# Last cross attention: outputs turned by VectorE in 32x32 blocks instead of by TensorE and ScalarE

**Profiler page.** The page is one execution under the profiler, slowest core; times in us unless marked ns, Lnnn a source line. Parts: engine busy times, 40 slices in busy tenths (PEclk is TensorE's granted clock), DMA queues, the critical chain, the costliest instruction groups (busy, mean ns, idle before and its releaser), DMA issues.

```text
span 404.6 us, 7627 instructions
## 1 busy us (share of the span) xinstructions
PE 348.0 (86%) x2784; PEld 184.6 (46%) x2800; DVE 261.7 (65%) x669; ACT 270.2 (67%) x379; POOL 167.3 (41%) x255
## 2 busy tenths in 40 slices
PE   4083999989899999988999899979889898998786
PEld 2052455644454544544445545443335456545454
DVE  3165367889999898862889788755228481832340
ACT  6792656586454568687766567678889874787342
POOL 6206003212244376767576456558638450202020
PEclk9996899999999999999999999999999999999899
DMA  6455714024121302103301212103102231000001
GB/s 201 129 172 161 257 45 126 12 77 127 42 78 47 114 3 81 37 10 116 90 29 30 93 41 80 19 6 109 23 11 81 60 115 28 26 6 27 2 8 44
DMA packets 36736, 27.94 MB, mean 69 GB/s; under 512 B 12495, under 2 KB 35727, under 8 KB 36444
## 3 DMA queue, kind: packets, MB, share of 16 engines
q1 hardware_dynamic: 36700, 27.47, 22.7%
HBM read 5.53 MB, written 1.05 MB: 16 GB/s over the span
## 4 chain that ended last, share of the span: by engine, by line
PE 58%; ACT 14%; DVE 12%; issue 5%; DMA 4%; POOL 4%; SPq 3%; DVEq 0%; ACTq 0%; POOLq 0%
PE ps_o L851 14%; PE ps_v L797 9%; PE ps_e L823 7%; DVE negm L682 7%; ACT e L584 4%; PE ps_v L884 4%; ACT rot L549 3%; PE ps_e L829 3%; PE ps_e L830 3%; PE ps_v L803 2%; PE ps_e L876 2%; PE ps_e L832 2%; SPq L415 2%; PE ps_v L865 2%; PE ps_e L759 2%
## 5 line engine op out<-in xcount | busy, mean ns | idle before, releaser
L682 DVE TENSOR_REDUCE negm<-ps_v 128x6 f32<-128x462 f32 (+5 forms) x272 | 153.8, 614 | 61.2 <-PE ps_v L797 45.5
L584 ACT ACTIVATE e<-ps_e 77x1024 f32<-77x1024 f32 (+2 forms) x192 | 147.4, 807 | 65.4 <-PE ps_e L823 34.8
L851 PE MATMUL ps_o<-e,v_st 77*32 77x512 f32 (+4 forms) x768 | 81.4, 498 | 1.9 <-ACT e L584 0.6
L509 POOL TENSOR_SCALAR_AFFINE_SELECT e<-e 128x256 f32<-128x256 f32 x128 | 51.1, 409 | 36.9 <-ACT e L584 35.5
L797 PE MATMUL ps_v<-k_flat,q_flat 96*128 96x512 bf16 (+3 forms) x256 | 59.8, 301 | 2.5 <-DMA k_flat<-k 0.8
L823 PE MATMUL ps_e<-q_flat,k_flat 128*128 128x384 bf16 (+3 forms) x240 | 48.6, 295 | 7.3 <-ACT e L584 2.5
L487 POOL TENSOR_TENSOR rstd<-var,minus_half 128x4 f32<-128x4 f32 x16 | 16.7, 1042 | 78.5 <-DVE var L638 78.2
L354 POOL TENSOR_TENSOR rot<-rot,tab 128x512 f32<-128x512 f32 (+1 forms) x28 | 27.6, 1007 | 48.2 <-ACT rot L549 48.1
L803 PE MATMUL ps_v<-causal,ident 128*128 128x128 bf16 (+2 forms) x176 | 43.0, 244 | 0.0
L797 PEld LDWEIGHTS ps_v<-k_flat,q_flat 96*128 96x128 bf16 x256 | 21.9, 97 | 33.8 <-DVE negm L682 18.8
L797 PEld LDWEIGHTS ps_v<-kc_flat,q_flat 96*128 96x128 bf16 x512 | 29.2, 103 | 16.6 <-issue 5.0
(11 more groups left out here) (105 smaller groups left out, 471.3 us busy)
## 6 DMA issues: line engine op xcount, KB each, us to landing
q_flat<-q SPq DMA_DIRECT2D x108, 128.0 KB
k_flat<-k SPq DMA_DIRECT2D x36, 128.0 KB
kc_flat<-kc SPq DMA_DIRECT2D x72, 19.2 KB
w<-in_weights SPq DMA_DIRECT2D x1, 1088.0 KB, 5.0
h_tr<-in_x_t SPq DMA_DIRECT2D x4, 256.0 KB, 3.1
resb<-in_x SPq DMA_DIRECT2D x4, 256.0 KB, 5.3
tab<-in_rope SPq DMA_DIRECT2D x1, 1024.0 KB, 8.1
out<-res SPq DMA_DIRECT2D x4, 256.0 KB, 2.3
```

Of the source, the lines that this page charges most:

```text
L509: pool.affine_select(out=both, in_=both, pattern=[[0, 2], [1, P]], compare_op=ALU.is_ge, fill=0.0, base=0, channel_multiplier=-1).then_inc ...
L584: act.activation(e[0:keys, place % 2, 2 * u:2 * u + 2, 0:cols], ps_e[0:keys, E_AT[at] % E_RING, :, 0:cols], ACT.Exp).then_inc(e_done, 1)
L682: dve.tensor_reduce(negm[n % RING][:, t, h:h + heads], src[:, 0:heads * keys].rearrange("p (h k) -> p h k", h=heads), AX_X, ALU.max, negat ...
L851: ins = pe.matmul(ps_o[32 * j:32 * j + 32, S - cols:S], v_st[n % RING][0:keys, at_v:at_v + 32], e[0:keys, place % 2, j, 0:cols], start=fir ...
```

**Starting point.**

| what | value |
|---|---|
| time, median of 3 runs | 406.52 us (405.43 to 408.57) |
| profiled execution, its own time | 406.29 us |
| its span in the trace | 404.6 us |
| granted TensorE clock, mean | 0.983 |
| PE busy | 348.0 us (86%) |
| DVE busy | 261.7 us (65%) |
| ACT busy | 270.2 us (67%) |
| POOL busy | 167.3 us (41%) |
| chain of waits, by engine | PE 58%, ACT 14%, DVE 12%, issue 5%, DMA 4%, POOL 4% |

**Computes.**

```python
# LAYER 0: cross attention, then a norm behind the sum
probs = e / (jnp.sum(e, axis=-1, keepdims=True) + 1e-09)
attn = jnp.einsum('bhqk,bhkd->bhqd', probs, vh)
out = attn.transpose(0, 2, 1, 3).reshape(B, -1, D) @ Wo.T + bo
x = layernorm(out + x) * ln_g + ln_b
# SELF: h = norm(x), causal attention
x = x + (a @ sa_wo + sa_bo)
# CROSS: the attention that the change is about
h = _ln(x, ln2_g, ln2_b)
q = _apply_rope((h @ ca_wq + ca_bq).reshape(B, L, H, HD) * scale, cos, sin)
k = _apply_rope((y @ ca_wk + ca_bk).reshape(B, 77, H, HD), cos, sin)
v = (y @ ca_wv + ca_bv).reshape(B, 77, H, HD)
a = softmax(einsum('blhd,bmhd->bhlm', q, k)) @ v        # (B, L, 128)
x = x + (a @ ca_wo + ca_bo)
h = _ln(x, ln3_g, ln3_b)
out = x + (gelu(h @ fc1_w + fc1_b) @ fc2_w + fc2_b)
```

**Patch.** For items 8 to 11 ("blockwise") VectorE reads the bank `ps_o` with `transpose`, which transposes each 32x32 block where it stands, so that queries lie on partitions within each block; it takes reciprocals of the sums, multiplies, and turns the blocks back. The two halves (8 heads each) then keep their 16 partitions to a head, with gaps, and go into `hat[n % RING]` and `h_tr[b]`. The product with the output weights takes both halves, so eight matmuls instead of four, against two copies of the weights (`w_spaced`) whose rows are spread over 128 partitions with zeros between: four memsets on POOL and 16 small transfers on SP, four behind the maxima of each of items 1 to 4. The steps "keep" and "norm" of these items use no step of TensorE or ScalarE and no bank of `ps_v`; the step "turn_out" is gone. Apart from that POOL now waits, in every item, until `hat` is written before it adds the next bias row to `res`, and the order of all steps is new.

```diff
--- before.py
+++ after.py
@@ -71,6 +71,8 @@
 
 LAYER0, SELF, CROSS = range(3)
 N_ATT = 3
+BLOCKWISE = (CROSS,)
+SPACED = [(a, half, d) for a in BLOCKWISE for half in range(2) for d in range(HD)]
 ITEMS = N_ATT * B
 RING = 2
 Q_RING = 3
@@ -113,6 +115,11 @@
     return out
 
 
+def blockwise(n):
+
+    return n // B in BLOCKWISE
+
+
 def maxima(n):
     return [("score", n, k) for k in range(len(UNITS[n // B]))] + [("max", n, 0), ("turn_max", n, 0)]
 
@@ -130,7 +137,7 @@
 
 def after(n):
 
-    out = [("turn_out", n, 0), ("sum", n, 0), ("stats", n, 0)]
+    out = ([] if blockwise(n) else [("turn_out", n, 0)]) + [("sum", n, 0), ("stats", n, 0)]
     if n // B == LAYER0:
         out += [("post_norm", n, 0), ("shift", n, 0), ("stats", n, 1)]
     return out + [("hat", n, 0), ("turn_hat", n, 0)]
@@ -182,15 +189,14 @@
 
 
 TAKES = (
-    "pppppppppvMpMMMMvMppMMMMMMpMpMpppMMMAAMAMMApAAAMMApAMMMAAMAMAMAAMppMAAMMppcAMcAcApMpMMAAAccAAMcMMAcA"
...
+    "ppppppppMpMppMMMvpMMpMMMMMMMvppppMMAMAMppMAAAAAAAMMMAAAAMMMAAMpMAMMMcvpMpMcAcpAMMcAccAApAMAMAMAcMMAp"
...
 )
 
 
@@ -206,12 +212,18 @@
 ORDER = order()
 
 
+def v_bank(kind, n):
+
+    return kind in V_UNITS and not (kind == "norm" and blockwise(n))
+
+
 def running(units):
 
     at, out = 0, []
-    for kind, *_ in ORDER:
+    for kind, n, _ in ORDER:
         out.append(at)
-        at += units.get(kind, 0)
+        if units is not V_UNITS or v_bank(kind, n):
+            at += units.get(kind, 0)
     return out
 
 
@@ -251,6 +263,7 @@
 
 
         w = sb("w", [P, N_W, P])
+        w_spaced = [several(2, f"w_spaced{a}_", [P, P]) for a in BLOCKWISE]
         vec = sb("vec", [P, N_V])
         row = sb("row", [P, N_R, P])
         tab = sb("tab", [P, N_T, S])
@@ -315,6 +328,8 @@
         rotated = sem("rotated")
         pv_done = sem("pv_done")
         o_copied = sem("o_copied")
+        spaced_set, spaced_in = sem("spaced_set"), sem("spaced_in")
+        o_turned = sem("o_turned")
         dve_done = sem("dve_done")
         q_split, k_split, kc_split = sem("q_split"), sem("k_split"), sem("kc_split")
         q_stacked, k_stacked, kc_stacked = sems(Q_RING, "q_stacked"), sems(RING, "k_stacked"), sems(Q_RING, "kc_stacked")
@@ -381,6 +396,10 @@
 
         def m_fills(n):
             return n // RING + 1
+
+        def o_halves(n):
+
+            return hat[n % RING][:].rearrange("p t d -> p (t d)"), h_tr[n % B][:]
 
         block = stack.enter_context(nc.Block())
 
@@ -448,6 +467,12 @@
                         sp.dma_start(w[:, W_FIRST:N_W], weights[:, W_FIRST:N_W]).then_inc(rest_in, 16)
                         inputs(3)
                         sp.dma_start(tab[:], rope).then_inc(tab_in, 16)
+                if kind == "turn_max" and 1 <= n <= 4:
+                    if n == 1:
+                        sp.wait_ge(spaced_set, 2 * len(BLOCKWISE))
+                    for of, half, d in SPACED[n - 1::4]:
+                        rows_ = slice(half * D // 2 + d, (half + 1) * D // 2, HD)
+                        sp.dma_start(w_spaced[BLOCKWISE.index(of)][half][d:P:VAT], weights[rows_, W_OUT[of]]).then_inc(spaced_in, 16)
                 if kind == "fc2":
                     sp.wait_ge(v_out, V_AT[at] + 1)
                     sp.dma_start(out[b].rearrange("(t p) d -> p t d", p=P), y[b][:]).then_inc(y_stored, 16)
@@ -491,6 +516,10 @@
                 pool.tensor_tensor(resb[b][:], src[b][:], row[:, r:r + 1, :].broadcast_to([P, T, D]), ALU.add)\
                     .then_inc(resb_ready[b], 1)
 
+            for pair in w_spaced:
+                for tile_ in pair:
+                    pool.memset(tile_[:], 0.0).then_inc(spaced_set, 1)
+
             for at, (kind, n, k) in enumerate(ORDER):
                 a, b = n // B, n % B
                 if (kind, n) == ("turn_max", 0):
@@ -512,6 +541,7 @@
                     inverse_deviation(b, a + 1 + k if a == LAYER0 else a + 2)
                 if kind == "hat":
 
+                    pool.wait_ge(hat_ready, n + 1)
                     add_row(b, res, NEXT_ROW[a])
 
         @block.scalar
@@ -583,7 +613,7 @@
                     cols = S - kt * P
                     act.activation(e[0:keys, place % 2, 2 * u:2 * u + 2, 0:cols], ps_e[0:keys, E_AT[at] % E_RING, :, 0:cols],
                                    ACT.Exp).then_inc(e_done, 1)
-                if kind == "keep":
+                if kind == "keep" and not blockwise(n):
                     act.wait_ge(pv_done, pv_at(n, len(STEPS[a]) // 2 * (k + 1)))
                     act.activation(o_un[n % RING][:, k, :], ps_o[:, :], ACT.Copy).then_inc(o_copied, 1)
                 if kind == "turn_out":
@@ -648,7 +678,7 @@
             for at, (kind, n, k) in enumerate(ORDER):
                 a, b = n // B, n % B
                 unit = V_AT[at]
-                if kind in V_UNITS:
+                if v_bank(kind, n):
                     dve.wait_ge(v_full, unit + 1)
                     src = ps_v[:, unit % V_RING, :]
                 if kind == "kc0":
@@ -691,7 +721,23 @@
                     linked(dve.tensor_tensor(mrest[:], neg[:], parts[:, :, 0, :], ALU.subtract))
                     linked(dve.tensor_copy(parts[:, :, 1, :], mrest[:]))
                     dve.tensor_tensor(parts[:, :, 2, :], mrest[:], parts[:, :, 1, :], ALU.subtract).then_inc(m_split, 1)
-                if kind == "norm":
+                if kind == "keep" and blockwise(n):
+                    dve.wait_ge(pv_done, pv_at(n, len(STEPS[a]) // 2 * (k + 1)))
+                    dve.transpose(o_un[n % RING][:, k, :], ps_o[:, :]).then_inc(o_copied, 1)
+                if kind == "norm" and blockwise(n):
+                    dve.wait_ge(o_copied, O_AT[PLACE[("keep", n, k)]] + 1)
+                    cells = o_un[n % RING][:, k, :].rearrange("p (m i c) -> p m i c", i=2, c=VAT)
+                    sums, inverse = cells[:, :, :, HD], den[:].rearrange("p t (m i) -> p (t m) i", i=2)
+                    if a == LAYER0:
+                        linked(dve.tensor_scalar(inverse, sums, 1e-9, None, ALU.add))
+                        sums = inverse
+                    linked(dve.reciprocal(inverse, sums))
+                    linked(dve.tensor_tensor(cells[:, :, :, 0:HD], cells[:, :, :, 0:HD],
+                                             inverse.unsqueeze(3).broadcast_to([P, S // 32, 2, HD]), ALU.mult))
+                    if k == 0 and n >= RING:
+                        dve.wait_ge(e_done, E_AT[PLACE[("turn_hat", n - RING, 0)]] + 1)
+                    dve.transpose(o_halves(n)[k], o_un[n % RING][:, k, :]).then_inc(o_turned, 1)
+                elif kind == "norm":
                     src = src.rearrange("p (t h c) -> p t h c", t=T, h=H // 2)
                     sums = src[:, :, :, HD]
                     if unit:
@@ -851,7 +897,7 @@
                         ins = pe.matmul(ps_o[32 * j:32 * j + 32, S - cols:S], v_st[n % RING][0:keys, at_v:at_v + 32],
                                         e[0:keys, place % 2, j, 0:cols], start=first, stop=last, skip_group_check=True)
                     ins.then_inc(pv_done, 1)
-                if kind == "norm":
+                if kind == "norm" and not blockwise(n):
                     pe.wait_ge(o_copied, O_AT[PLACE[("keep", n, k)]] + 1)
                     turn(dst, lambda t: o_un[n % RING][:, k, t * P:(t + 1) * P], ident).then_inc(v_full, 1)
                 if kind == "turn_out":
@@ -860,10 +906,18 @@
                 if kind == "sum":
                     if at == FIRST["sum"]:
                         pe.wait_ge(rest_in, 16)
-                    pe.wait_ge(e_done, E_AT[PLACE[("turn_out", n, 0)]] + 1)
-                    for t in range(T):
-                        ins = pe.matmul(dst[:, t * P:(t + 1) * P], o_tr[b][:, t * P:(t + 1) * P], w[:, W_OUT[a]],
-                                        start=True, stop=True, skip_group_check=True)
+                    if blockwise(n):
+                        pe.wait_ge(spaced_in, 16 * len(SPACED))
+                        pe.wait_ge(o_turned, 2 * sum(map(blockwise, range(n + 1))))
+                        for t in range(T):
+                            for half, of in enumerate(o_halves(n)):
+                                ins = pe.matmul(dst[:, t * P:(t + 1) * P], of[:, t * P:(t + 1) * P], w_spaced[BLOCKWISE.index(a)][half][:],
+                                                start=(t + half == 0), stop=(half == 1), skip_group_check=True)
+                    else:
+                        pe.wait_ge(e_done, E_AT[PLACE[("turn_out", n, 0)]] + 1)
+                        for t in range(T):
+                            ins = pe.matmul(dst[:, t * P:(t + 1) * P], o_tr[b][:, t * P:(t + 1) * P], w[:, W_OUT[a]],
+                                            start=True, stop=True, skip_group_check=True)
                     ins.then_inc(v_full, 1)
                 if kind == "turn_hat":
                     pe.wait_ge(hat_ready, n + 1)
```

(9 more changed lines are left out.)

**Effect.** Run time went down by 1.0%.

The changed kernel takes 401.69 us (median of 4 runs, 400.65 to 403.58) against 406.20 us in the kernel before: ratio 0.990, 95% interval 0.986 to 0.9939, so it is faster by 1.0%. The profiled execution took 402.05 us, with a span of 400.3 us.

A forecast was written before the change was run, and what follows sets the result against it. TensorE was taken to bound the stretch of the last cross attention, and step latency the last item's output behind 377 us. Gains of 2 + 1 + 1 = 4 us gave 402.5 us, range 397.5 to 408.

The forecast's parts named there:

- a relieved TensorE: Items ahead of the last: TensorE is relieved of 0.9 us per item; three items could give 2.6 us, 2 counted.
- the last item's shorter path: Last item, copy to end of output product: 4.4 to 6.4 us instead of 5.8, taken as 1.0 us of gain.
- POOL's wait: Keeps POOL's addition off the normalisation: about 0.7 us gained in the last item, a little in others, 1.0 us in all.
- The way to a slower kernel: New order with VectorE's added work delays maxima TensorE needs: 1.5 us in each of four items, about 408.5 us.
- VectorE's 2.8 us per item: Four block transpositions added to VectorE per item, estimated at 0.7 us each, for which it was said to have room.

**Why the time was forecast right, and what in the reasoning was not.**

**The total.** The forecast was 402.5 us, made of 2 us from a relieved TensorE, 1 us from the last item's shorter path and 1 us from POOL's wait. Measured were 401.69 us, 1.0% faster than before, and 401.59 us when measured again. That the sum came out so near is luck in part: no term stood for the new order, without which the same parts lose, and two of the three terms had another size or another cause than the forecast gave.

**The main cause.** The gain belongs to the new turning, the new order and POOL's wait together. The turning by itself takes 410.8 us (1.3% slower than before), the wait by itself 408.5 us (0.7% slower), the turning with the wait 414.7 us (2.2% slower), the order with the wait and the old turning 415.8 us even with the latest of its copies and products moved by hand (2.4% slower). Order and turning without the wait take 406.0 us, as long as before; all three take 401.7 us. With the new turning, the new order is worth about 5 us without the wait and 13 us with it. The order with neither was not measured. The step that failed is the one that added up the turning's relief, its latency and the wait as if each were worth its price in any order, and that gave the order a part only on the losing side.

**What ties turning and order together.** Outputs that pass from TensorE's bank through VectorE alone no longer queue on ScalarE. The new order uses this in the feed forward of an earlier item, where ScalarE has a table load and four activations to do: it puts the next item's output product between the two products of the feed forward. There TensorE had waited 1.09 us. The stretch from item 9's second half of outputs to item 10's first fell from 19.3 to 15.5 us, the largest single gain in the profile. With that one product and its statistics moved behind the feed forward, and nothing else changed, the stretch took 18.3 us and the kernel 405.4 us instead of 401.6. So this place is worth 2.8 of the 3.8 us by which the stretch fell. In the other direction, when the old copies by ScalarE were put in the new order, one of them came 5.8 us after its bank was complete, behind a table load and four activations. That copy shows the mechanism but not the loss: moved to 0.9 us after its bank, it left the kernel at 415.8 us. Why the new order is so bad for the old turning was not found.

**The relief of TensorE.** Twelve transpositions less and four matmuls more per item were taken as 0.9 us, and of the 2.6 us of three items 2 were to show. The instructions did as priced: the eight matmuls took 2.02 us at the full clock, the block transposition 0.71 us for the estimate of 0.7. A gain of this size shows in one stretch, from item 10's first half of outputs to the last item's second, at a granted clock of 1.00 each time: 25.9 us before, 23.3 in the change, and in the old order with the new turning 23.5 without the wait and 24.4 with it. So 1.5 to 2.6 us come with the turning in either order, near the 2 that were forecast. But the turning in the old order loses more than that one stretch earlier, 22.9 instead of 19.3 us, and is 1.3% slower in all, so the relief is not a term that can be added whatever the order.

**The path of the last item.** Said was 4.4 to 6.4 us instead of 5.8, with 1.0 us of gain. It takes 4.5 us, 1.3 us less, near the lower bound, as the granted clock stayed at 1.00 between 375 and 390 us where it had been 0.89. Most of this gain is that clock: in a run that only added POOL's wait to the old kernel, the old path ran at a clock of 1.00 and took 4.9 us, so at the same clock the turning is worth 0.4 us. The forecast was mis-sized here, since it compared a path measured at a lower clock with one that might run at the full one. The new path isn't safe from it: with one product moved it took 6.3 us in the profile, near the upper bound. The 0.7 us gained behind this path, 21.1 to 20.4 us, are the clock as well, as the old kernel with POOL's wait also needs 20.4. The Trainium skill, "VectorE: DVE Perf Modes", section "The three transpose paths", says that VectorE's transposition works in separate 32x32 blocks and not across them. The change agrees with that, since it multiplies while blocks stand turned and turns them back; the price is the second transposition, 0.71 us.

**POOL's wait.** The collision was read rightly: with the wait, the last normalisation takes 1.11 instead of 2.05 us. But no gain came from there, because the chain of waits runs beside it, through both products of the item before. The chain of before, then of after:

```profile
383.50 2.38 PE ps_e L876 x4
385.98 1.28 ACT L601
...
388.68 3.81 PE ps_v L884 x32
```

```profile
377.88 2.02 PE ps_v L914 x16
379.90 1.73 PE ps_e L930 x4
...
381.73 1.28 ACT L631
...
384.43 3.81 PE ps_v L938 x32
```

Only the first piece is shorter, 1.73 for 2.38 us, and that is the clock. The wait's worth lies elsewhere: the new order has more collisions (seven normalisations take 1.9 us or more without the wait, two in the kernel before), and without the wait that kernel takes 406.0 us. In the old order the same wait costs 2.4 us; in one place POOL stands 2.10 us in front of cuts of exponentials, but the whole cost was not traced. And the wait can move the collision: with the turning in the old order the addition fell on VectorE's multiplication, which took 1.32 us instead of 0.42. The forecast of 1 us in any order had neither the sign in one nor the size in the other.

**The way to a slower kernel.** Named was VectorE's 2.8 us per item, which would make maxima late and TensorE wait. This is what happens to the turning in the old order: TensorE waits 1.99 us for maxima in item 9, 2.88 with POOL's wait. There the granted clock was then 0.73 to 0.75 over 20 us, a multiplier that the forecast of 1.5 us per item lacked. The new order avoids it: between 330 and 360 us TensorE is busy 29.7 of 30 us, with VectorE at 24.9.

**What stays open.** The changed kernel reaches the last cross attention 3.7 us later than before. A stretch at a granted clock of 0.53 behind a wait of 3.59 us is part of this; how much is the clock, how much the order and how much the making of the spread weights was not separated, and a second profile had 2.5 us instead of 3.7. Nor is it known what the best order for the old turning would give.

**What to carry to other kernels.**

Where one string or list fixes the order of all engines, price a change of engine for some step together with its place. Ask first which queue the result no longer stands in, and what can now be put in the shadow of that queue's long work. Test parts of such a change alone, and read a loss as a mismatch with the order until a trace says more. A wait that keeps two engines from a collision pays only if nothing that is due stands behind it and if the work doesn't fall on another long step instead. Before a shorter path is called a gain, find a run in which the old path had the same granted clock.

**What the runs showed of the hardware that was not expected.**

A block transposition of 128x512 float32 takes 0.71 us, reading either the accumulation bank or on-chip memory: as much as an addition of this size (0.69). Some waits of TensorE are paid twice: behind idle times of 2 to 3.6 us the granted clock was 0.53 (in the change, after 3.59 us of waiting for the row of maxima at 182 us) and 0.73 to 0.75 (in item 9 of the turning in the old order), that is stretches at 1.2 GHz instead of 2.4, where the neighbouring stretches had 1.00. It need not be so: behind the same wait of 1.94 us in the last item, two profiles of the change had 1.00, and with one product moved two matmuls of the output product took 0.64 us instead of 0.39, and the rest of the kernel 3.0 us more.

A multiplication of 128x256 took 423 to 425 ns each of the 24 times that it read the accumulation bank and the reciprocals (the kernel before). With both inputs in on-chip memory it took 424 to 895 ns in the change, and up to 1328 ns beside an addition on POOL of 1.26 us (the turning and the wait in the old order). So the new turning has a step that POOL can stretch and the old one had not.
